# Attention and a routed expert layer on one core: gathered rows in place of scattered rows, experts converted within the loop

## The edit

- Instead of scattering rows into a sorted list, each row of xn (as halves, with its two gates behind it) is stored once, in token order, by two plain DMAs. A table, slot to token, is made on TensorE: one-hots of each choice's place in its tile (`hot_row`) times one-hots of its tile (`hot_tile`), 32 matmuls. GpSimd then gathers each of the 39 tiles by that table into SBUF, up to eight ahead, and the transposing DMA reads from there, four buffers in place of eight. The gate comes with the row, and the loads of token numbers and gates from DRAM are gone.
- Experts 0 to 2 are converted ahead of the loop and 3 to 7 within it, after tiles 0, 2, 4, 5 and 6; `hidden` waits for the conversions that its expert needs. The low half is VectorE's alone.
- k's transposes write over the turned x, all of them after the first four loads of the loop in the DMA queue, and the loops over tiles of k and v are ordered tile by tile, not by fours.
- Attention pairs enter the loop at tiles 5, 8, ... instead of 2, 5, ...; product and gate of the hidden layer share a buffer.

```diff
-XG = 8
-META = 13
+XG = 4
+GX = 8
+LATE = {0: 3, 2: 4, 4: 5, 5: 6, 6: 7}
-PAIR_AT = [2 + 3 * p for p in range(NP)]
+PAIR_AT = [5 + 3 * p for p in range(NP)]
...
-        kT = sb("kT", [P, TT, 2 * KD, P], F16)
+        kT = xT
+        un = sb("un", [P, TT * D])
+        uT = un
...
             def transpose_k(g):
                 sp.wait_ge(kl_ready, CH * (g + 1))
+                sp.wait_ge(u_done, 2 * (g + 1))
                 sp.dma_start_transpose(kT[:, CH * g:CH * (g + 1), :, :].rearrange("p t c i -> p (t c) i"),
                                        krow[:, :, :].rearrange("p t d -> p (t d)")).then_inc(kT_done, 16)
+            def load_x(t):
+                sp.wait_ge(gathered[t % GX], 16 * (t // GX + 1))
+                wait(sp, b_done, t + 1 - XG)
+                sp.dma_start_transpose(xg[t % XG], grow[t % GX][:, 0:D].bitcast(F16)).then_inc(xg_loaded[t % XG], 16)
+            for t in range(XG):
+                load_x(t)
             for g in range(TT // CH):
...
+                transpose_k(g)
+            for t in range(XG, ST):
                 load_x(t)
...
-            for t in range(TT):
-                scatter(slot[:, 0, t:t + 1], xrow[:, t, :]).then_inc(scattered1[t // CH], 16)
+            for h in range(2):
+                g.dma_start(half_tiles[:, TB * h:TB * (h + 1), :], xrow[:, TB * h:TB * (h + 1), 0:D + 2]
+                            ).then_inc(halves_stored, 16)
+            def gather(t):
+                if t >= GX:
+                    pool.wait_ge(xg_loaded[(t - GX) % XG], 16 * ((t - GX) // XG + 1))
+                    pool.wait_ge(gate_set, t - GX + 1)
+                g.indirect_dma_start(grow[t % GX], None, halves,
+                                     bass.IndirectOffsetOnAxis(ap=from_row[:, t:t + 1], axis=0)
+                                     ).then_inc(gathered[t % GX], 16)
+            pool.wait_ge(halves_stored, 32)
+            pool.wait_ge(from_ready, 1)
+            for t in range(GX):
+                gather(t)
...
-            for c in range(PADS):
-                scatter(padslot[:, c:c + 1], padrow[:, 2 * c:2 * c + ROW]).then_inc(pads_scattered, 16)
...
-                    scatter(slot[:, 1, t:t + 1], xrow[:, t, :]).then_inc(scattered2, 16)
...
             for t in range(ST):
+                if t + GX < ST:
+                    gather(t + GX)
                 if t in FIN_AFTER:
                     add_attention(*FIN_AFTER[t], t)
                 add_expert(t)
...
@@ ScalarE @@
+            for t in range(CH):
+                exps(t)
+            for p in range(4):
+                u_out(p)
+            for t in range(CH):
+                halves(t)
+            for t in range(CH, TT):
+                if t < CH + 4:
+                    u_out(t)
+                exps(t)
+                if t > CH:
+                    halves(t - 1)
+                if t == CH + 1:
+                    hi(1)
+                if t == TB + 2:
+                    hi(2)
+                if t == TB + 1:
+                    kv_halves(0)
+            halves(TT - 1)
...
+                if t in LATE:
+                    hi(LATE[t])
@@ VectorE, after the slots @@
+            v.tensor_tensor(hot_row, col_no[:].unsqueeze(1).broadcast_to([P, KT, P]),
+                            row_at.unsqueeze(2).broadcast_to([P, KT, P]), ALU.is_equal).then_inc(onehot_ready, 1)
+            chain(v.tensor_tensor(hot_tile[:, 1], tile16[:].unsqueeze(1).broadcast_to([P, KT, ST]),
+                                  tile_at.unsqueeze(2).broadcast_to([P, KT, ST]), ALU.is_equal))
+            for k in range(TOPK):
+                v.tensor_tensor(hot_tile[:, 0, k * TT:(k + 1) * TT, :], hot_tile[:, 1, k * TT:(k + 1) * TT, :],
+                                token_at, ALU.mult).then_inc(onehot_ready, 1)
+            maps(0)
+            maps(1)
+            v.tensor_copy(from_row[:], ps_table[:, 0:ST]).then_inc(from_ready, 1)
...
+            maps(2)
+            maps(3)
+            expert_lo(0)
+            for t in range(CH):
+                k_lo(t)
...
+            for t in range(CH, TT):
+                maps(t)
+                if t > CH:
+                    k_lo(t - 1)
+                if t == CH + 1:
+                    expert_lo(1)
+                if t == TB + 1:
+                    kv_blocks(0)
+                    kv_lo(0)
+                if t == TB + 2:
+                    expert_lo(2)
...
+            gate(0)
+            gate(1)
             for t in range(ST):
+                if t + 2 < ST:
+                    gate(t + 2)
...
+                if t in LATE:
+                    expert_lo(LATE[t])
@@ TensorE @@
+            def table():
+                pe.wait_ge(onehot_ready, 1)
+                for s in range(KT):
...
+                    last = mm(parts, hot_row[:, s, :], hot_tile[:, :, s, :], start=(s == 0), stop=(s == KT - 1),
+                              skip_group_check=True)
+                last.then_inc(table_done, 1)
+            for p in range(4):
+                u_proj(p)
+            table()
+            for t in range(CH):
+                u_proj(4 + t)
+                qv(CH + t)
+                if t == 0:
+                    pe.wait_ge(slot_ready, 3)
+                kv(t)
+            for t in range(CH, TT):
+                if t + CH < TT:
+                    qv(t + CH)
+                kv(t)
...
+                if t < E:
+                    have = pe.value_load(need[0:1, t:t + 1], min_val=1, max_val=E)
+                    pe.wait_ge(w_lo, have)
+                elif t == E:
+                    pe.wait_ge(w_lo, E)
```

More of the change, by code:

```diff
@@ L48 @@
 ST = TOPK * TOKENS // P + E - 1
-PADS = ST - TOPK * TOKENS // P
+KT = TOPK * TT
+DUMPS = 4
 WCOLS = 2 * KD * I + IC * D
 W1, W3, W2 = 0, KD * I, 2 * KD * I
-ROW = D + 2
+ROW = D + 4
 AC = E + 4 * D
@@ L143, in build @@
         warm = sb("warm", [P, 1])
-        padslot = sb("padslot", [P, PADS], I32)
+        from_row = sb("from_row", [P, ST], I32)
+        to_row = sb("to_row", [P, ST], I32)
+        second_choice = sb("second_choice", [P, ST])
+        gates = sb("gates", [P, ST])
+        need = sb("need", [P, ST], I32)
         tile_expert = sb("tile_expert", [P, ST], I32)
@@ L164, in build @@
         rstd2 = view(area, 3608, [2])
-        stage = regions[:, E * WCOLS:(E + 2) * WCOLS]
-        xg = [view(stage, (256 * r if r < 4 else 3088 + 256 * r), [2 * KD, P], F16) for r in range(XG)]
+        stage = regions[:, (E + 1) * WCOLS:(E + 2) * WCOLS]
+        xg = [view(stage, 256 * r, [2 * KD, P], F16) for r in range(XG)]
+        sh = [view(stage, 1024 + 512 * r, [I]) for r in range(2)]
+        hT = [view(stage, 2048 + 512 * r, [2, I], F16) for r in range(2)]
         xrow_words = xrow[:, :, :].rearrange("p t c -> p (t c)")
         ysb = [view(xrow_words, 256 * r, [D]) for r in range(RING)]
[L170 to L173, removed]
+        grow = [xrow_words[:, 256 * RING + 264 * r:256 * RING + 264 * r + D + 2] for r in range(GX)]
+        hot_row = view(un, TT * D // 2, [KT, P], F16)
+        hot_tile = view(stage, 0, [2, KT, ST], F16)
         bank = [psum(f"bank{i}") for i in range(8)]
-        ps_gate, ps_route, ps_total = bank[0], bank[1], bank[4]
+        ps_gate, ps_route, ps_total, ps_table = bank[0], bank[1], bank[4], bank[5]
         ps_qv, ps_kv = bank[2:4] + bank[6:8], bank[4:6]
@@ L181, in build @@
         ps_c0, ps_c1 = bank[6], bank[7]
-        slots = nc.dram_tensor("slots", [ST * P, ROW], F32, kind="Internal").ap()
+        halves = nc.dram_tensor("halves", [TOKENS, D + 2], F32, kind="Internal").ap()
         x_first = sem("x_first")
@@ L226, in build @@
         slot_ready = sem("slot_ready")
[L227 to L230, removed]
+        onehot_ready = sem("onehot_ready")
+        table_done = sem("table_done")
+        from_ready = sem("from_ready")
+        halves_stored = sem("halves_stored")
+        gathered = [sem(f"gathered{r}") for r in range(GX)]
+        gate_set = sem("gate_set")
         qv_done = sem("qv_done")
@@ L241, in build @@
         xg_loaded = [sem(f"xg_loaded{r}") for r in range(XG)]
-        meta_loaded = [sem(f"meta_loaded{r}") for r in range(META)]
         a_done = sem("a_done")
@@ L281, in build, with raw @@
         out_pairs = out[0:TOKENS, :].rearrange("(i j p) d -> p i j d", j=2, p=P)
-        slot_tiles = slots.rearrange("(s p) c -> p s c", p=P)
-        slots16 = slots.bitcast(F16).rearrange("(s p) c -> s p c", p=P)
+        half_tiles = halves.rearrange("(t p) c -> p t c", p=P)
         xrow16 = xrow[:, :, 0:D].bitcast(F16)
+        def raw(e):
+            return regions[:, (e + 1) * WCOLS:(e + 2) * WCOLS]
         def phase(t, back):
@@ L525, in halves, with exps @@
[L525 to L530, removed]
-                    a.activation(krow[:, r, 0:D], kv32[r][:, 0:D], ACT.Copy, bias=-SCALE
-                                 ).then_inc(kh_ready, 1)
-                    a.activation(kv32[r][:, 0:D], kv32[r][:, 0:D], ACT.Copy, bias=-SCALE
```

(163 more changed lines are left out.)

184 lines of the change are left out of this document (42 added, 142 removed).

## What the kernel has to compute

```python
# x: 2 x 1024 tokens of 256 numbers; 16 heads of 16; 8 experts, inner size 512, 2 experts for each token
xn = layernorm(x)                                 # no gain, no bias
q = k = elu(heads(xn @ Wqk + bqk));  v = heads(silu(xn @ Wv + bv));  u = silu(xn @ Wu + bu)
kv = einsum('bhnd,bhne->bhde', k, v)              # one matrix for each batch and head
o = u * (layernorm(einsum('bhnd,bhde->bhne', q, kv)) * ln_g + ln_b)
p, idx = top_k(softmax(xn @ gate_w.T), 2);  p = p / p.sum(-1)
y_e = (silu(xn @ w1_e.T) * (xn @ w3_e.T)) @ w2_e.T
return x + o @ Wo + bo + sum(p * y_e for the two e of idx)
```

## Where the time went without the edit

| | before |
|---|---|
| time, median of 3 runs | 306.81 us |
| profiled execution: its own time / its span | 307.72 us / 305.9 us |
| granted TensorE clock, mean share of full | 0.926 |
| busy: TensorE / VectorE / ScalarE / GpSimd | 241.2 / 182.4 / 153.4 / 150.6 us |
| busy from 100 to 110 us: TensorE / VectorE / ScalarE / GpSimd | 0.00 / 0.00 / 0.00 / 7.56 us |
| busy from 140 to 180 us: TensorE / VectorE / ScalarE / GpSimd | 40.00 / 28.64 / 20.14 / 13.45 us |
| busy from 260 to 306 us: TensorE / VectorE / ScalarE / GpSimd | 33.78 / 11.59 / 13.83 / 21.73 us |
| moved by DMA | 39.05 MB, 48,827 packets |

### Profiler output for the unedited kernel

The page is one execution under the profiler, slowest core; times in us unless marked ns, Lnnn a source line. Parts: engine busy times, 40 slices in busy tenths (PEclk is TensorE's granted clock), DMA queues, the critical chain, the costliest instruction groups (busy, mean ns, idle before and its releaser), DMA issues.

```text
span 305.9 us, 8185 instructions
## 1 busy us (share of the span) xinstructions
PE 241.2 (79%) x3060; PEld 210.9 (69%) x3060; DVE 182.4 (60%) x433; ACT 153.4 (50%) x288; POOL 150.6 (49%) x128
## 2 busy tenths in 40 slices
PE   0327999499932008999999999999999999999940
PEld 0117447156632008999999999999999999999930
DVE  3898899949982000759595857677776333333300
ACT  2876956996854001274545364453627333333420
POOL 6365448888987730042324425433543444337662
PEclk9999799869987556999999999999999999999995
DMA  6999952556773225467345366375566347615342
GB/s 208 404 427 426 426 207 71 138 117 212 290 157 107 104 86 111 64 82 96 54 54 71 41 102 89 49 93 67 77 81 95 55 71 82 78 19 57 48 56 34
DMA packets 48827, 39.05 MB, mean 128 GB/s; under 512 B 36914, under 2 KB 46130, under 8 KB 47604
## 3 DMA queue, kind: packets, MB, share of 16 engines
q0 software_dynamic: 9952, 15.38, 28.8%
q1 hardware_dynamic: 38836, 23.13, 27.1%
HBM read 18.01 MB, written 15.38 MB: 109 GB/s over the span
## 4 chain that ended last, share of the span: by engine, by line
PE 43%; POOL 19%; DMA 14%; DVE 9%; issue 9%; POOLq 3%; SPq 0%; ACT 0%; ACTq 0%; DVEq 0%
PE bank L1129 25%; POOL slots L409 18%; PE bank L1144 11%; DMA out<-xrow 7%; PE bank L1182 3%; DMA area<-x 3%; POOLq L430 3%; DVE kT L687 2%; DMA out<-xT 2%; PE bank L1159 2%; PE bank L1171 1%; DVE area L810 1%; DMA regions<-slots 1%; DMA slots<-xrow,slot 1%; DVE wa L693 1%
## 5 line engine op out<-in xcount | busy, mean ns | idle before, releaser
L1129 PE MATMUL bank<-regions 128*128 128x128 f16 x1872 | 113.2, 221 | 21.9 <-DMA regions<-slots 21.7
L1129 PEld LDWEIGHTS bank<-regions 128*128 x1872 | 109.4, 99 | 22.7 <-issue 22.2
L439 POOL DMA_INDIRECT out<-xrow x39 | 62.8, 1610 | 104.3 <-issue 37.6
L594 ACT ACTIVATE regions<-regions 128x512 f16<-128x512 f32 x39 | 24.6, 631 | 78.3 <-PE bank L1144 67.1
L1144 PE MATMUL bank<-regions 128*128 x468 | 57.3, 273 | 0.2 <-DVE regions L920 0.2
L915 DVE SCALAR_TENSOR_TENSOR regions<-bank,regions 128x512 f32<-128x512 f32 x39 | 27.0, 691 | 44.9 <-PE bank L1129 44.4
L920 DVE TENSOR_TENSOR regions<-regions 128x512 f16<-128x512 f32 x39 | 27.0, 692 | 40.8 <-ACT regions L594 40.8
L409 POOL DMA_INDIRECT slots<-xrow,slot x32 | 42.3, 1322 | 12.8 <-issue 9.5
L1144 PEld LDWEIGHTS bank<-regions 128*128 128x128 f16 x468 | 44.5, 98 | 5.1 <-DVE regions L920 0.5
L589 ACT ACTIVATE regions<-bank 128x512 f32<-128x512 f32 x39 | 23.2, 596 | 34.1 <-PE bank L1129 34.1
L1033 PE MATMUL bank<-wa,xT 128*128 128x512 f16 x96 | 26.5, 417 | 0.0
(11 more groups left out here) (142 smaller groups left out, 292.3 us busy)
## 6 DMA issues: line engine op xcount, KB each, us to landing
regions<-wexp SPq DMA_DIRECT2D x8, 1536.0 KB, 20.3
out<-xT POOLq DMA_DIRECT2D x8, 256.0 KB, 5.4
area<-x SPq DMA_DIRECT2D x2, 768.0 KB, 8.2
regions<-wattn SPq DMA_DIRECT2D x1, 1032.0 KB, 11.1
out<-padrow POOLq DMA_DIRECT2D x1, 896.0 KB
regions<-slots SPq DMA_TRANSPOSE x39, 3.2
xrow<-slots SPq DMA_DIRECT2D x39, 1.0 KB, 2.6
out<-xrow POOLq DMA_INDIRECT x39
```

The costliest lines, as they stand in the source:

```text
L439: g.indirect_dma_start(out, bass.IndirectOffsetOnAxis(ap=meta[:, t, 0:1].bitcast(I32), axis=0), ysb[t % RING], None, compute_op=ALU.add).t ...
L594: a.activation(hT[t % 2][:, 0, :], h32[t % 2], ACT.Copy).then_inc(hh_ready, 1)
L1129: last = mm(banks[t % 2][:, c * P:(c + 1) * P], block_of(e, w, at, P), xg[t % XG][:, KD * d + k, :], start=(k == 0 and n == 0), stop=(k == ...
```

## Expected

The prediction took the work before the expert loop, with its 39 GpSimd row scatters, to bound the kernel where the change acts. 306.8 - 7.5 (earlier start) + 2 (conversions) gave 301 us, range 290 to 312.

## Measured

The edit cost 9.4% of the run time.

The changed kernel took 334.7 us (median of 4 runs, 333.95 to 337.78), the kernel before 306.55 us (4 runs) beside it: a ratio of 1.094, 95% interval 1.0892 to 1.0988. The change costs 28.2 us.

A forecast was written before the change was run, and what follows sets the result against it.

The forecast's parts named there:

- The start of the loop: Ahead of the expert loop: with the scatters off the path, the loop starts at 108 us, about 7.5 before the old start.
- the chain through k: Ahead of the loop: four-tile groups of ScalarE's exponentials and halves, then transposes, end last: 67 + 17.5 + 17.5 + 6 = 108 us.
- the first transpose of k: Ahead of the loop: it queues behind four gathered tiles and ends at about 67 us.
- the two groups with a conversion: Groups two and three of k, each holding an expert conversion: about 12 us and a 5.4 us transpose each.
- The conversions: In the expert loop: five conversions, 5 x 3.35 us on VectorE, nearly as full there as TensorE; charged 2 us.
- strongest contrary case: In the loop: gathers issued ahead of ordered adds starve TensorE, 3 us at four drains, conversions 4 us more: 313 us.
- four drains: In the loop: drains for the attention rows, around each of which starved TensorE would lose some 3 us.
- the prediction's sum: Whole kernel: 306.8 - 7.5 for the earlier start + 2 for the conversions gives 301 us.

The follow-up runs named there:

- six variants: Changed kernel without late conversions 316.38 us; without loop gathers 324.18; without both 304.86; conversions three tiles apart 330.82, there low half one tile later 337.29; high halves alone 319.08.

## Review

### Why the prediction was wrong

The forecast was 301 us, range 290 to 312, faster with a chance of 0.58; the kernel went from 306.55 to 334.7 us. The main cause is the five conversions inside the expert loop: without them alone the kernel took 316.4 us, 18.3 us less, and tiles 0 to 7 went back from 52.3 to 36.1 us. The second is the gathers inside the loop, in GpSimd's stream with the adding scatters: without them alone it took 324.2 us, 10.5 us less. Without both it took 304.9 us, 29.8 us less, so the two account for the loss of 28.2 us.

**The start of the loop: right.** The prediction said that the chain through k, not the gathers, ends last ahead of the loop, and put the start at 108 us; it came at 109.7, against 115.6 before. The mechanism held, but the closeness of the number is in part luck, since its parts were off both ways: the first transpose of k landed at 73.3 us, not 67, the two groups with a conversion took 10.1 and 11.4 us, not 12, and their transposes 4.3 us, not 5.4.

**The conversions: the step that failed.** The prediction set 5 x 3.35 us of VectorE's work against tiles "where it would then be nearly as full as TensorE" and charged 2 us. Measured: 18.3. Comparing busy sums was the mistake. By busy time the low halves even fit: without the conversions VectorE was busy for 17.0 of the 36.1 us of tiles 0 to 7, and five low halves are 16.8 us more. What the sum leaves out is the order. The hidden layer goes by turns, ScalarE, VectorE, ScalarE, VectorE, with both engines in order, and TensorE has two sets of result banks. A conversion puts 2.75 us into one engine's order and then 3.36 us into the other's, ahead of the next product; VectorE stood 11.3 us waiting for the five high halves, which with its work is 45.1 us by this estimate, more than the 36.1.

TensorE was idle for 15.2 of the 52.3 us that tiles 0 to 7 then took, and 12.9 of them are two waits: 7.9 us for attention rows whose norm stood behind a low half on VectorE, and 5.0 us at tile 8, where the change makes TensorE wait for all eight conversions at once, a term that the prediction does not have. Behind the first wait 48 matmuls took 5.08 us in place of 2.84. More room helped only in part: three tiles apart, with the wait for all moved to tile 16, the kernel took 330.8 us, 3.9 us less, and up to 5 us of that time are gaps that the spreading itself may have added. With the high halves alone in the loop it took 319.1 us, so the low halves on VectorE, behind the high ones, carry most of the cost. How it splits between their own length, the wait for the high half and the place ahead of the attention's norm is not shown.

**GpSimd's stream: named, but left out of the sum.** The prediction put late gathers and slow conversions into its strongest contrary case, at 313 us, and nothing for the gathers into its sum. (The terms of that case, some 3 us at each of four drains and 4 us more for the conversions, add up to 317 from 301, not to 313; either lies above the stated range.) TensorE's waits for gathered tiles summed to 3.8 us; the larger part was the tail, 27.3 us after the last tile's start against 19.1 before. GpSimd's stream sets it: in the traces of the changed kernel and of its six variants the kernel ended 34.5 to 36.6 us after the last attention addition was issued, with nine ordered scatters behind it. With the gathers in the loop that issue came at 297.7 us, without them at 288.1, and the tail was 18.2 us. Both contrary effects came at once, and the larger was put at 2 us, or 6 in the contrary case, where it was 18.3; so the range ended 22.7 us below the time.

**The gain that was to be had.** Even with both costs taken out, work and all, the kernel was only 0.9% faster than before (0.9877 to 0.9945). In its trace, of the slowest of four runs, an earlier start of 5 us was given back by attention work moved three tiles later (2.5 us more between tiles 8 and 38, with no gain ahead of them) and by 2.7 us more of tail. That the earlier start would show in the end undiminished, as the prediction's sum has it, did not hold.

### What to carry to other kernels

Work moved into a loop whose limiting engine is full is not free because two other engines show idle time; if these two answer each other tile by tile in order, lay the added operations into that chain and see whether the buffers cover the delay, instead of adding busy times. A stream with ordered, landing-bound steps (here additions that each wait for one before) is a second pacemaker: what is added to it can move the end, as 31 gathers of about 1 us of issue each did by 10.5 us, transfers included. And a long prologue taken off the path is worth only what the next chain behind it leaves: here taking away 39 scatters, up to 112 us, let the loop start 3.9 to 5.9 us earlier, over the traces of the changed kernel and its six variants.

### What the runs showed of the hardware

An indirect DMA on GpSimd takes longer while VectorE makes a low half. In the changed kernel a gather's issue takes 0.98 us at 143.67, but 2.96 us at 151.67, beside a low half that runs from 150.43 to 153.79:

```profile
150.43 3.36 DVE L696 SCALAR_TENSOR_TENSOR regions<-regions 128x3072 f16<-128x3072 f32 x1 [2.32 <-ACT regions L492]
...
151.67 2.96 POOL L408 DMA_INDIRECT xrow<-halves,from_row  x1 [0.30 <-issue]
```

The next gather, at 159.77, shows the same (2.67 us, beside a low half up to 161.59). With the high halves alone in the loop no gather from 111 to 175 us took over 1.45 us, so it goes with the low halves. The Trainium skill, page "SBUF — State Buffer", section "SBUF: two separate sides" (SBUF is the on-chip memory that the engines work from), says that GpSimd and VectorE share a port pair under an exclusive lock, which a VectorE operation in a two-port mode or with two SBUF inputs holds for its whole length (the latter only against a GpSimd operation that reads SBUF). It also says that while VectorE runs a two-port operation GpSimd cannot write the descriptors of its DMAs. The trace agrees in kind: the low half has two SBUF inputs, the gather takes its row numbers from SBUF, and its issue ends 0.84 us after the low half. Which part of the issue is held up no run shows. No run took this effect alone, so its share of the loss is not known.

After TensorE had stood idle in the loop, its granted clock over the first eight tiles was 0.86 of full against 0.93 before (a mean over its two levels, 1.2 and 2.4 GHz). Tile 7's first 48 matmuls, behind the wait of 7.9 us, took 5.08 us at a granted clock of 0.53, and tile 8's, behind the wait of 5.0 us, took 4.22 us at 0.65; in a full stretch, at 1.00, they take 2.84 us. That is an extra 2.2 and 1.4 us, which the sum of waits does not show.
